# Heads kept turned, expert weights split where they are used, and one projection for keys and queries

## The edit

The head outputs stay turned: the centering matrix is now the stationary operand, in four matmuls of 512 columns that start as each group's product is done. The head variances come from one more matmul against a block matrix, the logarithm and exponential of the root work on 128x512 elements, and VectorE multiplies the root into the gate instead of into the heads; the sum of squares, the scaling and the turning back are gone. One projection gives keys in rows 0 to 63 and queries in rows 64 to 127; a transfer within SBUF fills the other half of each. The rows are ordered by half (even or odd value) first, so a unit's values are spread by eight transfers of 16 rows. w1 is loaded expert by expert in units 1 to 8, like w2, and is not split beforehand: the copy before each expert tile makes both parts. The order of the steps on ScalarE, TensorE and VectorE changes.

```diff
-        vrows = values_at.rearrange("u (g r) n -> u r g n", g=G)
+        vrows = values_at.rearrange("u (g j h) n -> u j h g n", g=G, j=2)
...
-                wait(sp, v_in[s.par], s.half * (DK * 16))
+                wait(sp, v_in[s.par], s.half * (2 * DK * 16))
                 sp.dma_start(values_at[s.par], vs[:]).then_inc(v_out, 16)
+                sp.wait_ge(k_sb, s.n + 1)
+                sp.dma_start(ks[HK:P, s.par, :], ks[0:HK, s.par, :]).then_inc(k_in[s.par], 16)
                 sp.wait_ge(v_out, (s.n + 1) * 16)
                 wait(sp, scan_sb, (s.n - 1) * G)
-                for k in range(DK):
-                    sp.dma_start(kv[k * 2 * H:(k + 1) * 2 * H, s.par], vrows[s.par]).then_inc(v_in[s.par], 16)
+                for j in range(2):
+                    for key in range(DK):
+                        at = j * HK + key * H
+                        sp.dma_start(kv[at:at + H, s.par], vrows[s.par, j]).then_inc(v_in[s.par], 16)
+                sp.wait_ge(q_sb, s.n + 1)
+                sp.dma_start(qs[0:HK, s.par, :], qs[HK:P, s.par, :]).then_inc(q_in[s.par], 16)
...
-            sp.dma_start(w1s[:], w1.rearrange("e d f -> d e f")).then_inc(w1_in, 16)
...
-                if k < 2:
-                    for e in range(k * E // 2, (k + 1) * E // 2):
-                        sp.dma_start(w2s[:, e], w2[e].rearrange("(t p) d -> p t d", p=P)).then_inc(expert_in, 16)
+                if 1 <= k <= E:
+                    sp.dma_start(w1s[:, k - 1], w1[k - 1]).then_inc(w1_in, 16)
+                    sp.dma_start(w2s[:, k - 1], w2[k - 1].rearrange("(t p) d -> p t d", p=P)).then_inc(expert_in, 16)
...
-                    nc.scalar.activation(ks[:, s.par], kbank, ACT.Copy, scale=DK ** -0.5).then_inc(k_sb, 1)
+                    nc.scalar.activation(ks[0:HK, s.par], qbank[0:HK, :], ACT.Copy, scale=DK ** -0.5).then_inc(k_sb, 1)
...
-                    act.wait_ge(q_ps, s.n + 1)
+                    act.wait_ge(k_ps, s.n + 1)
                     wait(act, qst_sb, (s.n - 1) * G)
-                    nc.scalar.activation(qs[:, s.par], qbank, ACT.Copy).then_inc(q_sb, 1)
+                    nc.scalar.activation(qs[HK:P, s.par], qbank[HK:P, :], ACT.Copy).then_inc(q_sb, 1)
...
             def head_root(s, k):
                 if has(k, 0, UNITS):
-                    act.wait_ge(hss_sb, s.n + 1)
-                    wait(act, on_sb, s.n)
-                    root(hss[:], hln[:], hrs[:], eps[:, 1:2], hln_sb, hrs_sb, s.n)
+                    act.wait_ge(var_ps, s.n + 1)
+                    wait(act, hgate_sb, s.n)
+                    root(tbank, hln[:], hrs[:], eps[:], hln_sb, hrs_sb, s.n)
...
                 decay_exp(s, k)
-                if k == 1:
-                    for e in range(0, E, 2):
-                        split_lead(e)
                 layer_apply(s - 2, k2)
                 row_fields(s - 2, k2)
                 square(s - 1, k1)
                 copy_v(s + 1, kn)
                 head_root(s - 1, k1)
+                copy_k(s + 1, kn)
                 gates(s, k)
                 softplus_in(s + 1, kn)
+                squares(s - 1, k1, 2)
                 softplus_exp(s + 1, kn)
-                copy_k(s + 1, kn)
-                squares(s - 1, k1, 2)
+                squares(s - 1, k1, 0)
+                layer_root(s - 1, k1)
+                copy_q(s + 1, kn)
                 softplus_ln(s + 1, kn)
-                squares(s - 1, k1, 0)
-                copy_q(s + 1, kn)
-                layer_root(s - 1, k1)
...
             def values(s, k):
                 if has(k, 0, UNITS):
                     pe.wait_ge(x_in[s.of(XB)], (s.turns(XB) + 1) * 16)
+                    wait(pe, v_sb, s.n)
+                    wait(pe, schain, s.n - 3)
+                    project(s, kbank, WV, v_ps)
+
+            def keys_queries(s, k):
+                if has(k, 0, UNITS):
                     wait(pe, k_sb, s.n)
-                    project(s, kbank, WV, v_ps)
-
-            def keys(s, k):
-                if has(k, 0, UNITS):
-                    pe.wait_ge(v_sb, s.n + 1)
-                    project(s, kbank, WK, k_ps)
+                    wait(pe, q_sb, s.n)
+                    project(s, qbank, WK, k_ps)
...
-            def heads(s, k):
-
-                if not has(k, 0, UNITS):
-                    return
-                pe.wait_ge(qst_sb, (s.n + 1) * G)
-                wait(pe, on_sb, s.n)
-                if k is None or k >= 2:
-                    pe.wait_ge(schain, s.n - 1)
-                for t in range(TL):
-                    for g in range(G):
-                        mm = nc.tensor.matmul(obank[:, t * P:(t + 1) * P], state[:, s.par, g, t * P:(t + 1) * P],
-                                              cen[:, g, :], start=(g == 0), stop=(g == G - 1))
-                mm.then_inc(o_ps, 1)
-
-            def turn_o(s, k):
-                if has(k, 0, UNITS):
-                    pe.wait_ge(on_sb, s.n + 1)
+            def heads(s, k, g):
+
+                if not has(k, 0, UNITS):
+                    return
+                if g == 0:
                     wait(pe, go_sb, s.n)
-                    turn(tbank, lambda t: on[:, s.par, t * P:(t + 1) * P], TL, on_t)
+                pe.wait_ge(qst_sb, s.n * G + g + 1)
+                mm = nc.tensor.matmul(obank, cen[:, g, :], state[:, s.par, g], start=(g == 0), stop=(g == G - 1))
+                if g == G - 1:
+                    mm.then_inc(o_ps, 1)
+
+            def variances(s, k):
+                if has(k, 0, UNITS):
+                    pe.wait_ge(osq_sb, s.n + 1)
+                    wait(pe, hln_sb, s.n)
+                    nc.tensor.matmul(tbank, per_head, osq[:], start=True, stop=True).then_inc(var_ps, 1)
...
                 values(s + 1, kn)
+                variances(s - 1, k1)
+                keys_queries(s + 1, kn)
+                decays(s + 1, kn)
                 residual(s - 1, k1)
-                decays(s + 1, kn)
                 if k2 == EARLY:
                     pe.wait_ge(carry_sb, EARLY + 1)
-                    pe.wait_ge(on_sb, EARLY + 2)
+                    pe.wait_ge(v_sb, UNITS)
                     nc.tensor.matmul(early_bank, tri_b[:, 1, :], mask[:, EARLY % 2, TL, :], start=True, stop=True)
                 positions(s - 2, k2)
-                turn_o(s - 1, k1)
-                keys(s + 1, kn)
                 project_o(s - 1, k1)
-                queries(s + 1, kn)
+                heads(s, k, 0)
+                heads(s, k, 1)
                 gate_inputs(s + 1, kn)
-                if k2 == EARLY:
-                    pe.wait_ge(early_sb, 1)
-                heads(s, k)
+                heads(s, k, 2)
+                heads(s, k, 3)
...
-            def split_rest(e):
-
-                dve.wait_ge(w1hi_sb, e // 2 + 1)
-                v.tensor_tensor(w1lo[:, e:e + 2, :], w1s[:, e:e + 2, :], w1hi[:, e:e + 2, :].bitcast(F32),
-                                ALU.subtract).then_inc(w1lo_sb, 1)
-
             def keys_values(s, k, g):
                 if has(k, 0, UNITS):
                     if g == 0:
-                        dve.wait_ge(k_sb, s.n + 1)
-                        dve.wait_ge(v_in[s.par], (s.half + 1) * (DK * 16))
+                        dve.wait_ge(k_in[s.par], (s.half + 1) * 16)
+                        dve.wait_ge(v_in[s.par], (s.half + 1) * (2 * DK * 16))
                     v.tensor_tensor(kv[:, s.par, g], kv[:, s.par, g], ks[:, s.par], ALU.mult).then_inc(kv_sb, 1)
...
-            def head_sum(s, k):
-                if has(k, 0, UNITS):
-                    dve.wait_ge(osq_sb, s.n + 1)
-                    wait(dve, hln_sb, s.n)
-                    v.tensor_reduce(hss[:], osq[:].rearrange("p (h e) -> p h e", e=DV), AX.X, ALU.add
-                                    ).then_inc(hss_sb, 1)
-
-            def head_apply(s, k):
+            def head_gate(s, k):
                 if has(k, 0, UNITS):
                     dve.wait_ge(hrs_sb, s.n + 1)
-                    wait(dve, on_t, s.n - 1)
-                    v.scalar_tensor_tensor(out=on[:, s.par].rearrange("p (h e) -> p h e", e=DV),
-                                           in0=obank.rearrange("p (h e) -> p h e", e=DV), scalar=DV ** 0.5,
-                                           in1=hrs[:].unsqueeze(2).to_broadcast([P, TL * H, DV]),
-                                           op0=ALU.mult, op1=ALU.mult).then_inc(on_sb, 1)
+                    dve.wait_ge(gate_sb, s.n + 1)
+                    v.tensor_tensor(gate[:, s.par], gate[:, s.par], hrs[:], ALU.mult).then_inc(hgate_sb, 1)
             def apply_gate(s, k):
                 if has(k, 0, UNITS):
-                    dve.wait_ge(on_t, s.n + 1)
-                    dve.wait_ge(gate_sb, s.n + 1)
+                    dve.wait_ge(hgate_sb, s.n + 1)
                     wait(dve, wo_ps, s.n)
-                    v.tensor_tensor(go[:], tbank, gate[:, s.par], ALU.mult).then_inc(go_sb, 1)
```

(105 more changed lines are left out.)

24 lines of the change are left out of this document (7 added, 17 removed).

## What the kernel has to compute

```python
q = _split_heads(inputs @ Wq, DK)
k = _split_heads(inputs @ Wk * SCALE, DK)
kg = _split_heads(inputs @ Wg1 @ Wg2, DK)
v = _split_heads(inputs @ Wv, DV)
gate = jax.nn.silu(inputs @ Wg + bg)
log_gate = jax.nn.log_sigmoid(kg) / GATE_NORM
o = _gla_scan(q, k, v, log_gate)   # state = state * exp(g) + k v; out = q . state
mu = jnp.mean(o, axis=-1, keepdims=True)
var = jnp.var(o, axis=-1, keepdims=True)
o = (o - mu) * lax.rsqrt(var + EPS)   # per head
x = _layernorm(x + (gate * o) @ Wo)
...
w_topk, sel = jax.lax.top_k(logits, K)   # K = 2 of 8 experts
h = jax.nn.silu(jnp.einsum('td,edf->tef', xt, w1))
y = jnp.einsum('tef,efd->ted', h, w2)
out = jnp.einsum('td,te->td', y, combine)   # for each token its two experts
x = _layernorm(x + out)
```

## Baseline

| | kernel before |
|---|---|
| median of 3 runs | 566.08 us |
| profiled execution, its own time | 565.39 us |
| its span in the trace | 563.0 us |
| granted TensorE clock, mean | 0.953 |
| TensorE busy | 466.8 us (83%) |
| VectorE busy | 413.9 us (74%) |
| ScalarE busy | 347.4 us (62%) |
| GpSimd busy | 319.6 us (57%) |
| DMA, bytes moved | 70.93 MB, mean 126 GB/s |

### Its profile

How to read it: one execution, slowest core, us unless ns; L and a number is a source line. 1 busy time by engine, 2 the same in 40 slices (tenths; PEclk the granted TensorE clock), 3 DMA queues, 4 the chain that set the end, 5 groups by cost and what they waited for, 6 DMA issues and landing times. The chain is left out here.

```text
span 563.0 us, 13753 instructions
## 1 busy us (share of the span) xinstructions
PE 466.8 (83%) x3335; PEld 389.7 (69%) x3336; DVE 413.9 (74%) x1340; ACT 347.4 (62%) x890; POOL 319.6 (57%) x296
## 2 busy tenths in 40 slices
PE   4558878888788878765899999999999999993892
PEld 2145555555555555555899999999999999993330
DVE  0579999999999999996566666666666666660695
ACT  1658677788787778745355555555555555553287
POOL 0000465777777757775776666666666666664021
PEclk9878988999999999969799999999999999998797
DMA  3976555555555554513422222222222222211895
GB/s 119 287 183 175 131 128 141 152 152 155 146 154 150 153 149 132 132 44 97 141 85 87 76 80 76 75 83 82 75 75 79 72 72 72 81 53 34 324 357 181
DMA packets 52800, 70.93 MB, mean 126 GB/s; under 512 B 8319, under 2 KB 30980, under 8 KB 52768
## 3 DMA queue, kind: packets, MB, share of 16 engines
q1 hardware_dynamic: 44128, 53.57, 33.4%
q0 software_dynamic: 8640, 17.00, 9.7%
HBM read 43.96 MB, written 27.49 MB: 127 GB/s over the span
## 5 line engine op out<-in xcount | busy, mean ns | idle before, releaser
L434 POOL DMA_INDIRECT expert_rows<-yres,slot x128 | 161.0, 1258 | 120.2 <-DVE yres L1005 73.1
L449 POOL DMA_INDIRECT expert_out<-yo,fdst x142 | 150.4, 1060 | 83.4 <-ACT yo L645 58.8
L847 PE MATMUL ps<-w2s,kv 128*128 x1136 | 139.8, 277 | 0.0
L847 PEld LDWEIGHTS ps<-w2s,kv 128*128 128x128 f32 x1136 | 134.4, 194 | 0.0
L832 PE MATMUL ps<-xb,state_r 128*128 128x256 f32 x852 | 117.1, 287 | 2.5 <-DVE state_r L1098 1.5
L832 PEld LDWEIGHTS ps<-xb,state_r 128*128 128x128 f32 x852 | 104.7, 190 | 2.9 <-issue 2.9
L645 ACT ACTIVATE yo<-ps,fw 128x128 f32<-128x128 f32 x142 | 44.5, 365 | 91.5 <-PE ps L847 91.5
L633 ACT ACTIVATE kv<-ps 128x512 f32<-128x512 f32 x142 | 84.9, 599 | 20.0 <-PE ps L832 7.6
L693 PE MATMUL ps<-xs,wx 128*128 128x512 f32 x160 | 84.4, 630 | 0.4 <-DVE wo_wogw L1054 0.4
L731 PEld LDWEIGHTS ps<-others_c,state 128*128 128x128 f32 x512 | 62.7, 204 | 26.8 <-DVE state L943 24.9
L731 PE MATMUL ps<-others_c,state 128*128 128x128 f32 x512 | 65.8, 290 | 14.3 <-DVE state L943 12.7
(11 more groups left out here) (128 smaller groups left out, 584.1 us busy)
## 6 DMA issues: line engine op xcount, KB each, us to landing
kv<-values SPq DMA_DIRECT2D x64, 256.0 KB, 4.7
xl<-expert_rows SPq DMA_DIRECT2D x71, 131.0 KB, 2.1
xs<-x SPq DMA_DIRECT2D x16, 256.0 KB
values<-vs SPq DMA_DIRECT2D x16, 256.0 KB, 2.0
state<-expert_out SPq DMA_DIRECT2D x16, 256.0 KB, 4.6
w1s<-expert_out SPq DMA_DIRECT2D x16, 256.0 KB, 5.0
out<-yres SPq DMA_DIRECT2D x16, 256.0 KB, 3.1
expert_out<-yo,fdst POOLq DMA_INDIRECT x142, 2.4
```

The lines of the kernel that those rows point to most:

```text
L434: pool.indirect_dma_start(out=rows, out_offset=bass.IndirectOffsetOnAxis(ap=slot[:, s % 2, m:m + 1], axis=0), in_=yres[:, s * TL + t, :], ...
L449: pool.indirect_dma_start(out=ybuf, out_offset=bass.IndirectOffsetOnAxis(ap=fdst[:, s.of(RB), t:t + 1], axis=0), in_=yo[:, s.of(RB), t, :] ...
L847: mm = nc.tensor.matmul(ps[:, 5 + s.par, t * P:(t + 1) * P], hb[:, s.par, f, t * P:(t + 1) * P], w2s[:, bass.ds(e, 1), f, :].rearrange("p ...
```

## A guess before measuring

VectorE was taken as the limit in the attention units, TensorE in the expert stage. 566 - 15 (VectorE work and remainders) - 2 (weight load) + 5.6 (ScalarE's root and softplus logarithm) = 554.6 us; predicted 555, range 545 to 567.

## On the chip

New time over old: 1.007, so slower.

The changed kernel takes 570.62 us (median of 20 runs, 567.17 to 574.66), the kernel before in the same comparison 566.18 us (median of 20, 563.42 to 570.24). The ratio is 1.007, with a 95% interval of 1.0047 to 1.0094: slower by 0.7%, a little over 4 us. The profiled execution of the changed kernel has a span of 569.8 us, against 563.0 us before.

What follows compares the result with a forecast made beforehand.

Steps and rivals of the forecast that it cites:

- VectorE's saved work: Attention units: dropping sum of squares and head scaling, adding one product of rows, saves 0.64 us a unit, 10.2 us over 16.
- The remainders of the weights: On VectorE: the four remainders of the weights are no longer made, 1,238 ns each, saving 5.0 us in all.
- The load of the weights: At the start: about 2 us saved, because weights no longer arrive in one 2 MB load beside the first spreads.
- ScalarE's longer root: Attention units: root on 512 columns instead of 64, with softplus logarithm last, gives back 0.35 us a unit, 5.6 us.
- The dearer second weight copy: Expert stage: costs nothing, since TensorE is always busy and VectorE has a third of its time free.
- The rival that was named: Attention units: ScalarE becomes the loop setting a unit's length, 0.8 us a unit over, about 574 us; slower given 0.16.

## Review

### Why the prediction was wrong

The prediction was 555 us, from 545 to 567, and faster by over 1% at 0.64; the kernel takes 570.62 us, 0.7% slower than before. The savings that it priced are there, one of them at half its size. The step that failed is one that it left out: the transfers. It counted VectorE's instructions and the steps on ScalarE, and gave the spread of the values (a unit of 512 tokens has its values stored to DRAM and read back into the rows of the scan) by eight transfers instead of four no price at all.

**Main cause: the values arrive later than VectorE needs them, because a unit's values are spread by eight transfers of 16 rows instead of four of 32.** The kernel before with this alone, the same bytes and nothing else of the change, took 579.64 us against 566.35 us, 13.3 us more (2.13%, 1.64 to 2.62), and VectorE's wait for the values rose from 7.7 to 20.4 us in it. In the changed kernel that wait is 22.2 us. No run put the four transfers back into the changed kernel, so that they cost as much there is inferred from the nearly equal wait. The keys' new transfer ahead of the spreads makes them another 1.1 us late there, but issuing it behind them brought nothing clear of noise (570.5 us). With eight transfers on both sides the rest of the change is a gain of 9.0 us (579.64 to 570.62), where 11.4 us were forecast for all of it. In the kernel before, the margin was about 1 us, an estimate: a unit's last spread was issued at 118.25 us, took 4.7 us to land by the median, and was needed at 124.04 us. Eight issues take 3.6 to 4.1 us on the sync queue in place of 1.8 to 2.0, and the packets of that queue, with the same bytes, took 219 us of the DMA engines' time instead of 188 us. How much of the 13.3 us belongs to the issuing and how much to the moving was not separated.

The Trainium skill, page SBUF — State Buffer, section "Door 1: The DMA port swizzle", states that a transfer's rate depends on how many of 16 memory ports its partitions reach, which bits 2 to 4 and 6 of the partition's number decide; its table gives four ports to rows 0 to 15 and eight to rows 0 to 31. The traces agree as far as they go: 128 KB in 16 rows took 4.4 us to land where 256 KB in 32 rows took 4.7 us. A part of the landing time that does not depend on the size would look the same, and no run changed the rows alone.

**VectorE's saved work: right in kind, about half the size.** Forecast were 0.64 us a unit, 10.2 us over 16 units. By the median a unit without a wait takes 13.47 us with the new work and 13.82 us with the old, 0.35 us less, 5.6 us over 16 units; of VectorE's busy time 0.49 us a unit are gone.

**The remainders of the weights: right.** Forecast were 5.0 us for what is left of w1 behind its first part, no longer made in two of the units. In the kernel before, these two took 16.07 and 16.44 us, most units behind them about 13.8 us, so 2.3 and 2.6 us went into them, 4.9 us.

**The load of the weights: right in kind, too small.** Forecast were 2 us for not loading w1 at once beside the first spreads. The changed kernel with the weights loaded as before took 576.46 us, so the new loading is worth 5.8 us.

**ScalarE's longer root: right in kind, near in size.** Forecast were 5.6 us given back, by the root and by the softplus logarithm that now ends ScalarE's unit. The logarithm costs next to nothing: VectorE waits 0.9 us for it, once, and 0.4 us before. With nothing but the square of the heads moved ahead of the row scaling on ScalarE, the changed kernel took 563.39 us, 7.2 us less. Part of this is not the root's own: ScalarE copies the keys behind the root, the keys' new transfer waits for that copy and the spreads wait behind the transfer, so a later root makes later values (the spreads begin 3.1 us behind the store, 2.4 us with the square first). ScalarE in the kernel after, one unit:

```profile
122.04 0.63 ACT L508 ACTIVATE dec<-soft 128x510 f32<-128x510 f32 x1 [1.83 <-DVE soft L898]
122.70 1.14 ACT L572 ACTIVATE yres<-ps,lrs 128x128 f32 x4
...
123.81 0.61 ACT L531 ACTIVATE osq<-ps 128x512 f32<-128x512 f32 x1
124.28 0.62 ACT L499 ACTIVATE vs<-ps 128x512 f32<-128x512 f32 x1
125.64 0.69 ACT L535 ACTIVATE hln<-ps,eps 128x512 f32<-128x512 f32 x1 [0.73 <-PE ps L727]
126.36 0.63 ACT L537 ACTIVATE hrs<-hln 128x512 f32<-128x512 f32 x1
```

The 0.73 us is ScalarE waiting for TensorE's variances; with the square first they run while ScalarE scales rows.

**The dearer second weight copy: not quite free.** It was put at nothing, since TensorE is the limit among the expert tiles. In the profiled executions the first ten tiles took 44.8 us against 43.7 us, and TensorE waited 2.3 us instead of 1.5 us for the second part of a copy there. In the other profiled kernels these tiles took 44.3 to 48.0 us with the new copy and 42.7 us with the old. How much of that is the copy itself was not tested.

**The rival that was named did not happen.** ScalarE was to become the loop that sets a unit. It waits for VectorE in every one of the 16 units, 33.0 us in all and 1.83 us in the unit above, so it isn't the limit. Its order of steps does matter, as the 7.2 us show, with its work unchanged.

**What the order of the transfers is worth: nothing, or a loss.** With the keys' transfer issued behind the spreads the kernel took 570.5 us, and the wait only changed its name, from the values to the keys; with the square first as well it took 567.0 us, 3.6 us more than with the square first alone.

The measured terms sum to -5.6 - 4.9 - 5.8 + 7.2 + 13.3 = +4.2 us, where +4.4 us were measured. So close an agreement is in part luck. The terms were taken in different kernels and overlap, and neither the ninth and tenth transfer of a unit, for keys and queries, nor the slower start of the expert tiles was priced by a run.

### What to carry to other kernels

Before a change cuts work on the busiest engine, look up how much earlier than needed its data arrive: here about 1 us a unit, and doubling the number of transfers for the same bytes used up that and more. Price a transfer by its issues and by its rows as well as by its bytes; the rows of the issuing queue show both. An engine's idle time of zero before an instruction says that its data came in time, not by how much, and the margin has to be worked out from issue, landing and use.

### What was not expected of the hardware

With a unit's values read back by eight transfers of 128 KB instead of four of 256 KB, and nothing else changed, the packets of the sync queue took 219 us of the DMA engines' time instead of 188 us, for the same 53.6 MB. In the changed kernel each of the small transfers landed hardly sooner than a large one does in the kernel before (4.4 and 4.7 us by the median).

A store of 256 KB that takes 2.0 us took 5.8 us, with no other transfer issued in the 9 us before it, when its 128 rows were written as four groups, with the rows of a group apart in DRAM. With reads besides that repeat their source four times, it took 14.5 us in a later unit, the loads of x, not changed, took 15.2 us instead of 4.2 us, and the kernel 742.77 us. The Trainium skill, page DMA: Bandwidth & Descriptors, section "Why a DMA increments its semaphore by 16 and not by 1", states that a transfer uses as many engines, up to 16, as divide the slowest dimension of both sides, which is four here; the trace agrees in direction, and the 5.8 us are within the factor of four that this would give. That the 14.5 us are more goes with a queue on which every transfer was late.
